# A graph network on one NeuronCore: the second layer's root, normalisation, turning and product moved, group by group, into the counts pass before it

**Trace summary.** One profiled execution on the slowest core, in us unless ns is written; L12 is line 12 of the kernel. 1 busy time (PEld: TensorE's weight loads), 2 busy tenths in 40 slices (PEclk: granted clock), 3 DMA queues, 4 the chain that ended last, 5 costly groups with the idle time before them and its releaser, 6 DMA issues.

```text
span 3922.1 us, 37110 instructions
## 1 busy us (share of the span) xinstructions
PE 2203.3 (56%) x11497; PEld 1368.2 (35%) x11497; DVE 1745.8 (45%) x2706; ACT 981.7 (25%) x1791; POOL 1607.2 (41%) x1664
## 2 busy tenths in 40 slices
PE   3111111111113666678989677777777777777389
PEld 2000000000001132454544455555555555555245
DVE  6121112111126223343423367666666666766742
ACT  0000000000001322200110145555555555555311
POOL 2766666666670000002000455555555555555300
PEclk7555555555555778878999788888888888888689
DMA  9999200000003978763358577777887777777443
GB/s 389 368 333 366 90 1 2 1 1 2 1 6 137 403 297 325 266 190 96 109 188 259 163 209 215 215 218 212 221 225 211 211 218 213 217 213 217 130 134 113
DMA packets 509104, 724.18 MB, mean 185 GB/s; under 512 B 70756, under 2 KB 366621, under 8 KB 509008
## 3 DMA queue, kind: packets, MB, share of 16 engines
q1 hardware_dynamic: 437444, 608.72, 47.2%
q0 software_dynamic: 65680, 109.05, 10.9%
q10 hardware_dynamic: 5884, 5.21, 0.4%
HBM read 402.27 MB, written 320.51 MB: 184 GB/s over the span
## 4 chain that ended last, share of the span: by engine, by line
PE 36%; another core or an unknown queue 28%; DVE 12%; issue 9%; DMA 8%; ACT 7%; SPq 0%; ACTq 0%; POOL 0%; DVEq 0%; POOLq 0%
PE PS L677 8%; DMA G<-adj_d 7%; PE PS L981 5%; PE PS L951 4%; PE PS L960 4%; PE PS L976 3%; PE PS L1006 2%; DVE V L1648 2%; PE PS L811 2%; PE PS L975 1%; DVE V L1649 1%; ACT OSF L1266 1%; ACT M L1259 1%; ACT D L1277 1%
## 5 line engine op out<-in xcount | busy, mean ns | idle before, releaser
L595 POOL DMA_INDIRECT G<-tab_sv,src_e x784 | 768.3, 980 | 648.7 <-PE PS L677 395.5
L605 POOL DMA_INDIRECT adj_d<-D,place x782 | 752.9, 963 | 410.3 <-issue 240.7
L733 PE MATMUL PS<-G,V 128*128 128x4 bf16 x391 | 41.8, 171 | 885.3 <-issue 488.5
L981 PE MATMUL PS<-M,ident 128*128 128x512 f32 x392 | 272.7, 785 | 334.3 <-ACT M L1259 247.4
L733 PEld LDWEIGHTS PS<-G,V 128*128 128x128 bf16 x391 | 33.6, 104 | 973.0 <-issue 529.2
L1656 DVE TENSOR_REDUCE D<-PS 128x8 f32<-128x24 f32 x98 | 17.5, 178 | 714.7 <-remote 710.8
L1955 DVE TENSOR_TENSOR_SCAN RB<-mring,RB,PS 128x512 f32<-128x512 bf16 x196 | 250.3, 1277 | 139.3 <-PE PS L981 132.6
L1935 DVE TENSOR_TENSOR_SCAN HTx<-PS,HTx,D 128x512 f32<-128x512 f32 x196 | 250.9, 1280 | 90.7 <-remote 49.2
L976 PE MATMUL PS<-VT 128*128 128x128 f32 x1568 | 287.1, 285 | 0.0
L595 POOL DMA_INDIRECT wlast<-wsum_d,last_i x25 | 23.9, 957 | 627.7 <-DVE last_i L1867 620.4
L1266 ACT ACTIVATE OSF<-PS 128x512 f32<-128x512 f32 x392 | 212.3, 593 | 269.9 <-PE PS L677 160.6
(11 more groups left out here) (402 smaller groups left out, 4694.3 us busy)
## 6 DMA issues: line engine op xcount, KB each, us to landing
frac_d<-OSF SPq DMA_DIRECT2D x196, 512.0 KB
adj_d<-RB SPq DMA_DIRECT2D x7, 12800.0 KB, 44.0
G<-adj_d SPq DMA_DIRECT2D x161, 512.0 KB, 6.1
run_d<-RB SPq DMA_DIRECT2D x4, 12992.0 KB
VT<-run_d SPq DMA_DIRECT2D x196, 256.0 KB
wts_d<-X SPq DMA_DIRECT2D x149, 256.0 KB, 6.3
mring<-cut_d SPq DMA_DIRECT2D x196, 128.0 KB
HTx<-seg_d SPq DMA_DIRECT2D x196, 128.0 KB
```

What stands on the lines that cost most here:

```text
L595: pool.indirect_dma_start(dest, None, table, bass.IndirectOffsetOnAxis(ap=idx, axis=0)).then_inc(done, 16)
L605: pool.indirect_dma_start(adj_d, bass.IndirectOffsetOnAxis(ap=place[:, 2 * w + k:2 * w + k + 1], axis=0), pay[:, w, k, :], None).then_inc( ...
L981: nc.tensor.matmul(PS[:, q, :], ident[:, :], Ee[:, q, :], start=False, stop=True, skip_group_check=True).then_inc(leaky, 1)
```

**Timings so far.**

| | us |
|---|---|
| time, median of three runs | 2889.89 |
| the profiled execution, span (its own device time is not given apart from it) | 3922.1 |
| PE busy, of the span | 2203.3 (56%) |
| DVE busy | 1745.8 (45%) |
| POOL busy | 1607.2 (41%) |
| ACT busy | 981.7 (25%) |
| pass 1's last tile to the copy of pass 2's first chunk (1956.7 to 2032.7) | 76.0 |

**Computes.**

```python
h = max(layernorm(x), 0);  x = x + L0(h)   # two gated steps: agg = sum over edges of [h_src, h_dst] W, then sigmoid/tanh gates
h = max(layernorm(x), 0);  x = x + L1(h)   # L1: deg = 1 + sum of weights; dis = 1/sqrt(deg)
#   out[v] = dis[v] * ( sum over edges u->v of w[u,v] * dis[u] * (h[u] @ W)  +  dis[v] * (h[v] @ W) ) + b
h = max(layernorm(x), 0);  x = x + L2(h)   # attention, per edge
h = max(layernorm(x), 0);  x = x + L3(h)   # mean over neighbours
```

**Change tried.** The second layer's preparation is cut into groups and moved into pass 1. With group `ORDER[i]`:

- ScalarE takes the root (`node_root`), and VectorE normalises (`node_normal`), just ahead of the gates of the next group. The root for `dis` is taken ahead of the second group's gates, and `norms()` moves there too.
- TensorE turns groups 0 to 3 of `ORDER` behind the ninth tile of chunks 3 to 6 (`turned_node`), and multiplies them behind the fifteenth (`xw`), in PSUM banks 0 and 1. ScalarE's copies stand ahead of the copy of the fold. Groups 4, 5 and 6 follow the last gates, in banks 5 to 7.
- In pass 1 the last chunk's sum is turned ahead of the second to last group's gates instead of behind them.
- Pass 2's first chunk takes its blocks in `ORDER` (`WORDER`), is issued between the last turnings and products (`first_chunk`), and its first 24 tiles use slots 0 to 5 only. Load 24 is the first to wait for the gates (`gdve`).
- Three semaphores are merged into others, `lnv` and `hg` are counted anew.

```diff
+WORDER = [[b for g in ORDER for b in range(4 * g, 4 * g + min(4, NBR - 4 * g))]] + [list(range(NBR))] * (NCH - 1)
+SIX = 24
+WSLOT = [n % 6 if n < SIX else (n - SIX + 6) % 8 for n in range(NTL)]
+WPREV = [max([m for m in range(n) if WSLOT[m] == WSLOT[n]], default=None) for n in range(NTL)]
...
                     if n == 4:
                         sp.wait_ge(gdone, NQ1 + NQ)
+                    if n == SIX:
                         sp.wait_ge(gdve, 4 * NG)
-                    if n >= 8:
-                        sp.wait_ge(tdone, n - 7)
+                    if WPREV[n] is not None:
+                        sp.wait_ge(tdone, WPREV[n] + 1)
...
                         if s >= 1 and b == first + 3:
                             turned(s - 1)
+                        if within is not None:
+                            within(s, b)
                         if s >= 1 and b == max(first + 4, 19):
                             nodes(s - 1)
+                    if d == 1 and s == NCH - 1:
+                        turned(s)
                     if s >= 1:
                         after(ORDER[s - 1])
-                turned(NCH - 1)
+                if d != 1:
+                    turned(NCH - 1)
                 nodes(NCH - 1)
                 after(ORDER[-1])
...
+            def turned_node(i, bank):
+                g = ORDER[i]
+                pe.wait_ge(hg, i + 1)
+                if bank < 4:
+                    pe.wait_ge(gdve, 2 * st["gr"] - 1)
+                if i >= 1:
+                    pe.wait_ge(tre, TRE_R1 + i)
+                turn4(bank, [H[:, 4 * g + k, :] for k in range(KB(g))]).then_inc(tr, 1)
+
+            def xw(i, bank):
+                g = ORDER[i]
+                pe.wait_ge(tre, TRE_R1 + i + 1)
+                if i >= 1:
+                    pe.wait_ge(mev, i)
+                for k in range(KB(g)):
+                    last = nc.tensor.matmul(PS[:, bank, k * P:(k + 1) * P], HT[:, g * 512 + k * P:g * 512 + (k + 1) * P], WD[:, 0, :], start=True, stop=True)
+                last.then_inc(mm, 1)
...
-                    dense_pass(1, tile1, gates, 4 * EARLY)
+                    def within(s, b):
+                        if s >= 3 and b == 8:
+                            turned_node(s - 3, 0)
+                        if s >= 3 and b == 14:
+                            xw(s - 3, 1)
+                    dense_pass(1, tile1, gates, (4 * EARLY, 4 * EARLY), within)
...
+            def first_chunk(n):
+                for at in range(behind[0], n):
+                    g = WORDER[0][at] // 4
+                    pe.wait_ge(mev, ORDER.index(g) + 1)
+                    weights(0, at, PS[:, 4, 0:CWD(ORDER[0])])
+                behind[0] = n
+
+            pe.wait_ge(xev, 2 * NCH)
+            turned_node(NG - 3, 5)
+            first_chunk(1)
+            xw(NG - 3, 6)
+            turned_node(NG - 2, 5)
+            first_chunk(5)
+            xw(NG - 2, 7)
+            first_chunk(4 * (NG - 1) - 3)
+            turned_node(NG - 1, 5)
+            xw(NG - 1, 6)
+            first_chunk(NBR)
...
-            dense_pass(2, weights, used)
+            dense_pass(2, weights, used, (NBR,))
...
+                    def second(g):
+                        i = ORDER.index(g)
+                        if i == 1:
+                            act.wait_ge(disv, 1)
+                            nc.scalar.activation(dis[:, :], cum[:, :], ACT.Sqrt).then_inc(sq, 1)
+                        if i >= 1:
+                            node_root(i - 1)
+                        gates(g)
+                    take_agg(1, AT, lambda s: act.wait_ge(gdone, NQ1 + (QDONE[s])), second, before)
+                    taken_node(NG - 3, 5)
+                    taken_xw(NG - 3, 6)
+                    taken_node(NG - 2, 5)
+                    taken_xw(NG - 2, 7)
+                    node_root(NG - 1)
+                    taken_node(NG - 1, 5)
+                    taken_xw(NG - 1, 6)
...
+                    def node_normal(i):
+                        g = ORDER[i]
+                        k = block(g)
+                        dve.wait_ge(lns, 2 + i)
+                        step(v.reciprocal(rstd[:, k], rstd[:, k]))
+                        v.scalar_tensor_tensor(H[:, k, :], V[:, k, :], 0.0, row(rstd, g), ALU.max, ALU.mult).then_inc(hg, 1)
+
                     def second(g):
+                        i = ORDER.index(g)
+                        if i == 1:
+                            norms()
+                        if i >= 1:
+                            node_normal(i - 1)
                         gates(g)
```

More of the change, by code:

```diff
@@ L695, in _ @@
             pe.wait_ge(eld, 16 * 9)
-            for n, (tab, ready, b0) in enumerate(((src_f, srcd, 0), (w_t, srcd, 2), (dst_f, dstd, 4))):
-                pe.wait_ge(ready, 1)
+            for n, (tab, ready, b0) in enumerate(((src_f, 2, 0), (w_t, 2, 2), (dst_f, 1, 4))):
+                pe.wait_ge(dstd, ready)
                 for b in range(EB):
@@ L904, in prefix, with dense_pass @@
                 nc.tensor.matmul(PS[:, 7, 32:32 + NBR], ones[:, :], deg[:, 0:NBR], start=True, stop=True).then_inc(pfx, 1)
-            def dense_pass(d, tile, after, early=0):
+            def dense_pass(d, tile, after, early=(), within=None):
                 def turned(s):
@@ L924, in dense_pass @@
                 for s in range(NCH):
-                    first = early if s < 2 else 0
+                    first = early[s] if s < len(early) else 0
                     if s >= 2:
@@ L1233, in ln_sqrt, with take_agg @@
                 nc.scalar.activation(rstd[:, 0:NBR], tmpn[:, 0:NBR], ACT.Sqrt).then_inc(lns, 1)
-            def take_agg(d, cols, raw, after):
+            def take_agg(d, cols, raw, after, before=None):
                 for s in range(NCH + 1):
+                    if before is not None:
+                        before(s)
                     if s >= 1:
@@ L1415, in _, with taken_node @@
                 else:
-                    take_agg(1, AT, lambda s: act.wait_ge(gdone, NQ1 + (QDONE[s])), gates)
-            act.wait_ge(disv, 1)
-            nc.scalar.activation(dis[:, :], cum[:, :], ACT.Sqrt).then_inc(sq, 1)
-            ln_sqrt(2)
-            for s in range(NG + 1):
-                if s < NG:
-                    take(groups(HT)[s:s + 1])
-                if s >= 1:
-                    g = s - 1
-                    act.wait_ge(mm, state["mm"] + 1)
-                    for k in range(KB(g)):
-                        last = nc.scalar.activation(V[:, 4 * g + k, :], PS[:, 6 + g % 2, k * P:(k + 1) * P], ACT.Copy, scale=dis[:, 4 * g + k:4 * g + k + 1])
-                    last.then_inc(mev, 1)
-                    state["mm"] += 1
+                    def taken_node(i, bank):
+                        g = ORDER[i]
+                        act.wait_ge(tr, TRE_R1 + i + 1)
+                        nc.scalar.activation(groups(HT)[g], PS[:, bank, 0:KB(g) * P], ACT.Copy).then_inc(tre, 1)
+                        state["tr"] += 1
@@ new lines, in taken_xw @@
+                    def taken_xw(i, bank):
+                        g = ORDER[i]
+                        act.wait_ge(mm, i + 1)
+                        if i == 0:
+                            act.wait_ge(disd, 1)
+                        for k in range(KB(g)):
+                            last = nc.scalar.activation(V[:, 4 * g + k, :], PS[:, bank, k * P:(k + 1) * P], ACT.Copy, scale=dis[:, 4 * g + k:4 * g + k + 1])
+                        last.then_inc(mev, 1)
+                        state["mm"] += 1
@@ new lines, in node_root, with before @@
+                    def node_root(i):
+                        k = slice(4 * ORDER[i], 4 * ORDER[i] + KB(ORDER[i]))
+                        act.wait_ge(lnv, 2 + i)
+                        nc.scalar.activation(rstd[:, k], tmpn[:, k], ACT.Sqrt).then_inc(lns, 1)
+                    def before(s):
+                        if 3 <= s < NCH:
+                            taken_node(s - 3, 0)
+                            taken_xw(s - 3, 1)
+                    def second(g):
[6 more added lines that the diff above has]
+                        gates(g)
```

70 lines of the change are left out of this document (30 added, 40 removed).

**After the run.** The kernel now needs 0.64% less time.

The changed kernel took 2870.95 us (median of 4 runs, 2868.75 to 2872.13), the kernel before on the same chip 2890.59 us (4 runs): ratio 0.9936, 95% interval 0.9922 to 0.9951, faster by 19.6 us, of which the interval allows 14 to 22.5. Forecast were 2870.6 us and 19.3 us less. In a later comparison the ratio was 0.9940 (0.9922 to 0.9957; 2872.52 against 2888.55 us).

The account below looks back on a forecast made before the run. Bound taken: a chain over four engines at pass 1's end, then the DMA stream of loads. First chunk's copy at T = 56.9 against 76.2, so 2889.9 - 19.3 = 2870.6 us; range 2867 to 2874 (0.74), 8 in 10: 2865 to 2881.

Parts of the forecast that it names:

- Inside the pass: Pass 1's chunks that take the moved groups: added work taken to cost 0 us, bounds -1 and +4.3.
- Rival 2: Moved work delays the gates inside pass 1: 33 us lost, 14 more than won, about 2904 us; chance 0.06.
- Turning first, fold, last gates: End of pass 1: last gates end at T = 22.65 (us from the last counts tile), against 25.9 before.
- the thinnest cover: End of pass 1: ScalarE's root and table load end at T = 21.7, 1 us before the sigmoid can start.
- The first wait and the clock: Behind tile 0: TensorE waits about 3 us, then 1.2 GHz for four microseconds, stretching the stream's start by about 1 us.
- Rival 1: Clock stays down through the first weight chunk, tiles at 1.7 us: about 2889 us; chance 0.09.
- The last variance: Behind the last gates: the last group's variance is done at T = 33, 10.1 us behind the sigmoid.
- The DMA stream: First weight chunk: load 7 at T = 28.8, 18 loads in 23.9 us, load 20 landing at 48.2, load 24 at 52.7.
- The chain behind tile 20: End of first weight chunk: turning, copy, product and scaled copies to T = 52.5, then four tiles to 55.9.
- The sum: Copy of the first weight chunk at T = 56.9, against 76.2: 19.3 us less, 2870.6 us.
- about 1 us: End of pass 1: by the skill's drain figure, two table switches make the last sigmoid this late, time 2871 to 2872.

Follow-up runs that it names:

- double_tables: Changed kernel with two more ScalarE table loads ahead of each of six groups' gates; 2877.47 us, ratio 0.9970 to the kernel before.
- half_bytes: Changed kernel, first weight chunk's loads reading 227 KB of contiguous other weights instead of 455 KB of adjacency; 2862.30 us, ratio 0.9916 to the kernel before.
- tiles_first_again: tiles_first run once more, unchanged; 2865.49 us, ratio 0.9924 to the kernel before.
- spread_tail: early_tiles with the last turning moved ahead of tile 17 and the last product ahead of tile 19; 2865.94 us, ratio 0.9914 to the kernel before.
- after_again: The changed kernel once more, in a later comparison; 2872.52 us, ratio 0.9940 to the kernel before.
- after: The changed kernel itself, first measurement and profile; 2870.95 us, ratio 0.9936 to the kernel before.
- late_turn: Changed kernel with the last counts sum turned behind the second to last gates again; 2874.91 us, ratio 0.9948 to the kernel before.
- early_tiles2: early_tiles with six more tiles ahead of the last gates; 2863.16 us, ratio 0.9930 to the kernel before.
- before_again: The kernel before, unchanged, run for a second profile; 2889.59 us, ratio 0.9992 to the kernel before.
- chunk_last: Changed kernel with all 25 tiles of the first weight chunk behind the last product; 2881.17 us, ratio 0.9965 to the kernel before.
- early_tiles: Changed kernel with six tiles of the first weight chunk ahead of the second to last gates; 2859.71 us, ratio 0.9919 to the kernel before.
- tiles_first: Changed kernel with tiles 1 to 4 of the first weight chunk ahead of the fifth group's product; 2867.97 us, ratio 0.9921 to the kernel before.

**Why the prediction was right, and where it was not.**

- *Inside the pass*: 0 was taken, with -1 to +4.3; it was +0.6. The fold's waits went from 1.58 to 0.38, as forecast, and the periods are 0.13 longer. Rival 2 fell with it; double_tables shows that 3 us more of table loads a group still wouldn't show there.
- *Turning first, fold, last gates*: gates end at T = 22.6, forecast 22.65. That this is 3.3 us earlier than before holds for the one profile only: it is 1.6, since the fold's low clock in the profile before was of that execution. The slack at the root, "the thinnest cover", was 1 us in the forecast and is 0.90.
- *The first wait and the clock*: forecast 3 us and 1.2 GHz for four microseconds; 2.55 us, and 0.66 over five (1371 to 1376). Rival 1 (it stays down) fell: from 1376 it is 1.00, though waits of 0.6 to 0.7 us stand between the tiles.
- *The last variance*: T = 32.9, forecast 33.
- *The DMA stream*: this term was mis-sized. Tile 20 was to end at about T = 50 with the microsecond for the clock; it did at 51.3. Load 7, from which the sum runs, went out at T = 30.1, not 28.8, and from there to the end of tile 20 it was 21.2 us, not 20.2. The rate at the end was the one forecast: 404 GB/s over the 16 us from 1382, with six slots as with eight. So the missing microsecond lies at the stream's start, where it was 308 GB/s over the six microseconds from 1376. Whether the slow tiles or the six slots brought it stays open, since no run varies either alone. half_bytes shows that the loads set this stretch, tiles_first_again that it varies by up to a microsecond.
- *The chain behind tile 20*: 7.1 us to the copy, forecast 6.9.
- *The sum*: the copy came at T = 58.45, forecast 56.9. And the passage from which 19.3 was taken off was 2.3 us too long, 1.7 of it by a low clock in one execution. Between the second profile of before and after the traces place 15.9 us, 15.5 of it here, so the agreement of 19.3 with 19.6 is partly luck: two misses of 1.5 and 2.3 us are covered by the noise of the comparison. The 0.2 to 1.05 us less in the weight chunks were not forecast.
- On table loads the Trainium skill ("ScalarE: Activation LUTs", What ACT_TABLE_LOAD costs) adds a drain of about 1380 ns to each switch; here double_tables' rows show 1.28 us and no drain, so the measurement decides. By its figure the last sigmoid would have been some 0.5 us late, an estimate from one drain of 1.38 us and the 0.90 us of slack (the first load of the pair stands ahead of a wait of 5.23 us, which covers its drain); the prediction's "about 1 us" was too much. It started 0.2 us behind the gates: not late.

**What to carry to other kernels.**

When the next stage's transfers wait for slots that its own first work frees, the place of that first work sets when the DMA engines start: here six ready tiles, put ahead of gates that they delay by 4.7 us, still won 6 us of the passage (with the clock that stayed up in it). Once the last load binds, filling waits ahead of it wins next to nothing (spread_tail). And a stage is best measured between two fixed instructions in more than one execution before a term is taken from it: one execution had put 2.3 us into it, 1.7 of them by a lowered clock.

**What the runs showed of the hardware.**

I had expected the clock to fall behind a wait of some 2.7 us and only there. The length of the wait doesn't say whether it falls. It fell, to 0.66 or 0.67 over some five microseconds, behind waits of 2.54, 2.55, 2.58 and 2.70 us (after_again, after, half_bytes, the first profile of before). It stayed at 1.00 behind waits of 2.55 us at the same place in late_turn and early_tiles2, behind 2.92 us in before_again and late_turn, at the same fold as the 2.70, and behind 3.33 us in chunk_last, where it then fell behind 3.69 us. Behind tile 20, with waits of 0.69 and 1.23 us, it stayed up in after, early_tiles and tiles_first_again and fell in tiles_first (0.56 over 3.8 us) and late_turn. A drop cost about 1.6 us at these places, as much as one of these edits, and 3.4 us in chunk_last.
